# Padded and re-laid-out loads, a second issuing queue and a new load order in a DLRM tower kernel

## The diff under test

- Tables and W0 are padded and re-laid on the host so that they have 128 (tables A: 125 rows before; W0: 117) or 80 partitions (tables B: 79) and one long run for each partition; x0 has 60 rows in place of 59.
- x0 goes to DRAM as one tensor for each chunk, and the order of the shifts (which of the 3 row blocks and 7 steps holds which shift) is changed so that a load of `l0_right` reads 3 to 7 following rows as one run.
- Four small loads move to ScalarE's queue.
- SyncE's order: ids, W0, four banks of W1, the tables, the rest of W1 in two parts; before, it was tables, W1 in two parts, W0.
- TensorE waits for each bank of W1's low half in the first tile, not for all before the loop. VectorE splits 6 banks (4 before) and GpSimd 4; VectorE folds W0 (GpSimd before) and copies two of the four x0 quarters (one before), behind the splits.
- The plan of the second chunk is moved later, and its products start at bank 5 of the first tile.

```diff
@@ -39,8 +39,8 @@
...
 PA = RA // VA
-PB = -(-RB // VB)
-PAD_B = PB * VB - RB
+PB = 16 * -(-RB // (16 * VB))
+PA_PAD = 128
...
@@ -49,14 +49,14 @@
...
 N_BC = NS // BC
-SPREAD_AHEAD = 3
+SPREAD_AHEAD = N_BC
 NA_FIRST = 2 * GA
...
 P0 = ND * F
-ROWS = F + ND * NT0 - 1
+ROWS = F + ND * NT0
 N = 512
...
@@ -65,7 +65,11 @@
...
-LOADS = {1: (0, 2, 4, NT0)}
+LOADS = {1: (0, 3, NT0)}
+W1_PARTS = ((0, 2), (2, 4), (4, 7), (7, 10))
...
@@ -77,7 +81,7 @@
...
-NBANK_DVE = 4
+NBANK_DVE = 6
...
@@ -132,12 +136,11 @@
-EARLY = 2
-SECOND = Plan({(0, 1): (2,), (0, 3): (3,)},
-              {(0, 0): (0, 1), (0, 2): (2,), (0, 4): (3, 4), (0, 6): (5, 6)},
-              {(0, 1): (0,), (0, 3): (1,), (0, 5): (2, 3), (0, 7): (4,), (0, 9): (5,), (1, 1): (6,)},
-              {(0, 6): (0,), (0, 8): (1,), (1, 0): (2,), (1, 1): (3,), (1, 2): (4,), (1, 3): (5,), (1, 5): (6,)},
-              (1, 4), (1, 5), (1, 7))
+SECOND = Plan({(0, 5): (0,), (0, 7): (1,), (0, 9): (2, 3)},
+              {(0, 6): (0,), (0, 8): (1,), (1, 0): (2, 3), (1, 2): (4,), (1, 3): (5,), (1, 5): (6,)},
+              {(0, 9): (0,), (1, 1): (1, 2), (1, 3): (3, 4), (1, 5): (5,), (1, 6): (6,)},
+              {(0, 9): (0,), (1, 1): (1,), (1, 2): (2,), (1, 4): (3,), (1, 5): (4,), (1, 6): (5,), (1, 8): (6,)},
+              (1, 8), (1, 9), (1, 9))
 LATER = Plan({(0, 1): (0,), (0, 3): (1,), (0, 5): (2,), (0, 7): (3,), (1, 1): (4,), (1, 3): (5,), (1, 5): (6,)},
...
@@ -165,7 +168,7 @@
...
-WARM = (8, 24, 4, 2)
+WARM = (8, 28, 12, 2)
...
@@ -177,7 +180,7 @@
...
-    x0_rows = nc.dram_tensor("x0_rows", [ROWS, COLS], fp32)
+    x0_rows = [None] + [nc.dram_tensor(f"x0_rows{q}", [ROWS, WIDTH[q]], fp32) for q in range(1, Q)]
...
@@ -226,7 +229,7 @@
...
         l0_right_all = sb("l0_right", [128, NT0 * N])
-        l0_right = l0_right_all[0:P0, :].rearrange("p (t n) -> p t n", t=NT0)
+        l0_right = [l0_right_all[0:P0, 0:NT0 * w].rearrange("p (t n) -> p t n", t=NT0) for w in WIDTH]
         products_all = sb("products", [128, NT0 * N])
...
@@ -246,7 +249,7 @@
         w2_flat = w2_sb[:, :, :].rearrange("k j h -> k (j h)")
-        tab_a = w2_flat[0:PA, 0:NA * VA * D].rearrange("p (f v) -> p f v", f=NA)
+        tab_a = w2_flat[0:PA_PAD, 0:NA * VA * D].rearrange("p (f v) -> p f v", f=NA)
         tab_b = w2_flat[0:PB, NA * VA * D:NA * VA * D + NB * VB * D].rearrange("p (f v) -> p f v", f=NB)
...
@@ -254,8 +257,8 @@
...
         first_products = scaled[:, :, :, :].rearrange("p k i n -> p (k i n)")[0:P0, 0:NT0 * W_FIRST].rearrange("p (t n) -> p t n", t=NT0)
-        w0a_sb = products_all[0:P0, 2 * N:2 * N + NT0 * H].rearrange("p (t h) -> p t h", t=NT0)
-        w0b_sb = products_all[0:P0, 2 * N + NT0 * H:2 * N + 2 * NT0 * H].rearrange("p (t h) -> p t h", t=NT0)
+        w0a_sb = products_all[:, 2 * N:2 * N + NT0 * H].rearrange("p (t h) -> p t h", t=NT0)
+        w0b_sb = products_all[:, 2 * N + NT0 * H:2 * N + 2 * NT0 * H].rearrange("p (t h) -> p t h", t=NT0)
...
@@ -355,41 +358,36 @@
...
             sp.dma_start(ids_sb[:, :], a["ids"]).then_inc(ids_loaded, 16)
-            sp.dma_start(consts[:, :], a["consts"]).then_inc(consts_loaded, 16)
-            sp.dma_start(eye[:, :], a["eye"]).then_inc(eye_loaded, 16)
-            for k, (f0, f1) in enumerate(((0, NA_FIRST), (NA_FIRST, NA))):
-                sp.dma_start(tab_a[:, f0:f1, :], bass.AP(a["tables_a"].tensor, f0 * RA * D, [[VA * D, PA], [RA * D, f1 - f0], [1, VA * D]])
-                             ).then_inc(tab_a_loaded[k], 16)
-            sp.dma_start(tab_b, bass.AP(a["tables_b"].tensor, 0, [[VB * D, PB], [RB * D, NB], [1, VB * D]])
-                         ).then_inc(tab_b_loaded, 16)
-            for k, cols in enumerate((slice(0, NBANK // 2 * N), slice(NBANK // 2 * N, F * H))):
-                sp.dma_start(w1_sb[:, cols], a["w1"][:, cols]).then_inc(w1_loaded[k], 16)
             sp.dma_start(w0a_sb, a["w0a"]).then_inc(w0_loaded, 16)
             sp.dma_start(w0b_sb, a["w0b"]).then_inc(w0_loaded, 16)
-            sp.dma_start(bias[:, 0:3 + C1 + C2], a["bias"]).then_inc(bias_loaded, 16)
-            sp.dma_start(b1_rows[:, :], bass.AP(a["b1"].tensor, 0, [[0, 128], [1, H]])).then_inc(bias_loaded, 16)
+            for k, (n0, n1) in enumerate(W1_PARTS):
+                cols = slice(n0 * N, min(n1 * N, F * H))
+                sp.dma_start(w1_sb[:, cols], a["w1"][:, cols]).then_inc(w1_loaded[k], 16)
+                if k == 1:
+                    for i, (f0, f1) in enumerate(((0, NA_FIRST), (NA_FIRST, NA))):
+                        sp.dma_start(tab_a[:, f0:f1, :], a["tables_a"][:, f0:f1, :]).then_inc(tab_a_loaded[i], 16)
+                    sp.dma_start(tab_b, a["tables_b"]).then_inc(tab_b_loaded, 16)
...
-                at, w = 128 * CHUNKS[q][0], WIDTH[q]
+                w = WIDTH[q]
                 t0, t1 = LOADS.get(q, (0, NT0))[k:k + 2]
-                left, right = l0_left[:, q % 2, 0:w], l0_right[:, :, 0:w]
                 if k == 0:
-                    sp.dma_start(left, bass.AP(x0_rows, at, [[0, ND], [COLS, F], [1, w]])).then_inc(l0_loaded[q][0], 16)
+                    for delta in range(ND):
+                        sp.dma_start(l0_left[F * delta:F * (delta + 1), q % 2, 0:w], x0_rows[q][0:F, :]).then_inc(l0_loaded[q][0], 16)
                     if q >= 2:
...
                 for delta in range(ND):
-                    sp.dma_start(right[F * delta:F * (delta + 1), t0:t1, :],
-                                 bass.AP(x0_rows, (delta + ND * t0) * COLS + at, [[COLS, F], [ND * COLS, t1 - t0], [1, w]])
+                    sp.dma_start(l0_right[q][F * delta:F * (delta + 1), t0:t1, :],
+                                 bass.AP(x0_rows[q], (NT0 * delta + t0) * w, [[w, F], [w, t1 - t0], [1, w]])
                                  ).then_inc(l0_loaded[q][k], 16)
             sp.wait_ge(x0_kept, TURN)
-            for k, cols in enumerate((slice(W_FIRST, W_FIRST + WIDTH[1]), slice(W_FIRST + WIDTH[1], COLS))):
-                sp.dma_start(x0_rows[:, cols], x0[:, cols]).then_inc(x0_stored[k], 16)
             for q in range(1, Q):
-                if q <= 2:
-                    sp.wait_ge(x0_stored[q - 1], 16)
+                sp.dma_start(x0_rows[q][:, :], x0[:, 128 * CHUNKS[q][0]:128 * CHUNKS[q][1]]).then_inc(x0_stored[q], 16)
+            for q in range(1, Q):
+                sp.wait_ge(x0_stored[q], 16)
                 if q >= 3:
...
@@ -415,8 +413,6 @@
...
-            pool.wait_ge(w0_loaded, 32)
-            nc.gpsimd.tensor_tensor(w0_sb[:, :, :], w0a_sb, w0b_sb, ALU.add).then_inc(w0_folded, 1)
             for n in range(NBANK_DVE, NBANK):
...
@@ -431,10 +427,9 @@
...
                 if t == POOL_PAIRS[0]:
-                    pool.wait_ge(l0_loaded[1][0], 16 * (1 + ND))
-                if t in LOADS[1][1:]:
-                    pool.wait_ge(l0_loaded[1][LOADS[1].index(t)], 16 * ND)
-                nc.gpsimd.tensor_tensor(products[:, t, 0:WIDTH[1]], l0_left[:, 1, 0:WIDTH[1]], l0_right[:, t, 0:WIDTH[1]], ALU.mult
+                    pool.wait_ge(l0_loaded[1][0], 16 * 2 * ND)
+                    pool.wait_ge(l0_loaded[1][1], 16 * ND)
+                nc.gpsimd.tensor_tensor(products[:, t, 0:WIDTH[1]], l0_left[:, 1, 0:WIDTH[1]], l0_right[1][:, t, :], ALU.mult
                                         ).then_inc(pool_products_made, 1)
...
@@ -470,7 +465,10 @@
...
+            act.dma_start(consts[:, :], a["consts"]).then_inc(consts_loaded, 16)
+            act.dma_start(eye[:, :], a["eye"]).then_inc(eye_loaded, 16)
+            act.dma_start(bias[:, 0:3 + C1 + C2], a["bias"]).then_inc(bias_loaded, 16)
+            act.dma_start(b1_rows[:, :], bass.AP(a["b1"].tensor, 0, [[0, 128], [1, H]])).then_inc(bias_loaded, 16)
             act.wait_ge(warm_made, 1)
...
@@ -486,19 +484,20 @@
...
                                  ACT.Copy).then_inc(spread_made, 1)
-            nc.scalar.activation(spread[:, 1:, :].rearrange("k t (i j) -> k (t i) j", j=F),
-                                 bass.AP(eye, 0, [[128, ROWS], [1, ND * NT0], [1, F]]), ACT.Copy).then_inc(spread_made, 1)
-            for n in range(NBANK):
-                if n % (NBANK // 2) == 0:
-                    act.wait_ge(w1_loaded[n // (NBANK // 2)], 16)
-                cols = slice(n * N, min(n * N + N, F * H))
-                nc.scalar.activation(w1_hi[:, cols], w1_sb[:, cols], ACT.Copy).then_inc(w1_hi_made, 1)
-            act.wait_ge(small_kept, 1 + [f1 >= ROWS - F for _, f1, _, _ in GROUPS].index(True))
-            nc.scalar.activation(emb[:, F:ROWS, :], emb[:, 0:ROWS - F, :], ACT.Copy).then_inc(wrapped, 1)
+            nc.scalar.activation(spread[:, 1:, :].rearrange("k t (i j) -> k t i j", j=F),
+                                 bass.AP(eye, 0, [[128, ROWS], [1, NT0], [NT0, ND], [1, F]]), ACT.Copy).then_inc(spread_made, 1)
+            for k, (n0, n1) in enumerate(W1_PARTS):
+                act.wait_ge(w1_loaded[k], 16)
+                for n in range(n0, n1):
+                    cols = slice(n * N, min(n * N + N, F * H))
```

(53 more changed lines are left out.)

## The program it belongs to

```python
e = stack([tbl_f[ids[:, f]] for f in range(39)], axis=1)     # [1024, 39, 16]
# tables: 17 fields of 1000 rows, 7 of 1250, 11 of 12500, 4 of 125000 (16 floats a row)

def _cin_layer(X0, Xi, W, b):                                 # H = 128, F0 = 39
    Wr = W.reshape(H, F0_, Fi)
    return einsum('hjk,bjd,bkd->bhd', Wr, X0, Xi) + b[None, :, None]

Xi = e; res = []
for W, b in ((W0, b0), (W1, b1), (W2, b2)):                   # Fi = 39, 128, 128
    Xi = _cin_layer(e, Xi, W, b)
    res.append(Xi.sum(axis=2))
h = concatenate([concatenate(res, axis=1), dense_ctx], axis=1)
h = maximum(h @ W_top1 + b_top1, 0.0)
h = maximum(h @ W_top2 + b_top2, 0.0)
y = h @ W_top3
```

## The kernel as it stood

| what | value |
| --- | --- |
| median of 3 runs | 264.0 us (263.28 to 265.88) |
| profiled execution, span of its slowest core (5) | 262.3 us |
| spans of the other cores | 258.0 to 261.7 us |
| busy: PE, DVE, ACT, POOL | 197.6, 163.2, 125.3, 159.2 us |
| chain that ended last | DMA 31%, PE 24%, SPq 20%, DVE 19% |
| 16 DMA engines, mean over the span | 63 GB/s; fastest slice of 6.6 us: 310 GB/s |
| load of W2, 2,496 KB over 128 partitions, issue to landing | 13.5 us |

### Profiler output for the unedited kernel

How to read it: one execution, slowest core, us unless ns; L and a number is a source line. 1 busy time by engine, 2 the same in 40 slices (tenths; PEclk the granted TensorE clock), 3 DMA queues, 4 the chain that set the end, 5 groups by cost and what they waited for, 6 DMA issues and landing times.

```text
span 262.3 us, 3194 instructions; the slowest of 8 cores (258.0 to 262.3 us)
## 1 busy us (share of the span) xinstructions
PE 197.6 (75%) x936; PEld 160.9 (61%) x936; DVE 163.2 (62%) x442; ACT 125.3 (48%) x387; POOL 159.2 (61%) x151
## 2 busy tenths in 40 slices
PE   6270001994991019993899999989999999999996
PEld 6270001894870017781676888858888768887895
DVE  2165000688310069962999979999697999988201
ACT  2132000473030058480886578965577763778102
POOL 5771000069400019998599989999999998798100
PEclk9686555598598558999599999999999999999999
DMA  2431039500055511643002641005449500000000
GB/s 34 106 66 25 23 103 290 162 7 6 34 117 92 88 52 42 86 82 82 12 0 47 94 85 53 0 2 47 67 89 310 214 1 2 1 0 0 2 0 1
DMA packets 9206, 16.58 MB, mean 63 GB/s; under 512 B 1246, under 2 KB 5373, under 8 KB 8805
## 3 DMA queue, kind: packets, MB, share of 16 engines
q1 hardware_dynamic: 8709, 16.26, 26.8%
q0 software_dynamic: 480, 0.12, 0.8%
HBM read 15.96 MB, written 0.42 MB: 62 GB/s over the span
## 4 chain that ended last, share of the span: by engine, by line
DMA 31%; PE 24%; SPq 20%; DVE 19%; issue 3%; POOL 2%; ACT 0%; DVEq 0%; POOLq 0%
DMA l_right<-x_rows 22%; SPq L366 9%; DVE acc L729 8%; DMA b_rows<-in_b 6%; DVE products L680 5%; PE y_ps L882 5%; SPq L383 5%; PE y_ps L883 5%; PE y_ps L886 5%; PE y_ps L939 3%; DMA x_rows<-x_place 3%; SPq L363 2%; SPq L361 2%; DVE w_lo L650 2%; DVE products_lo L688 2%
## 5 line engine op out<-in xcount | busy, mean ns | idle before, releaser
L540 ACT ACTIVATE scaled<-y_ps,x_t 128x128 f32<-128x128 f32 x296 | 84.9, 377 | 35.2 <-PE y_ps L886 34.9
L729 DVE SCALAR_TENSOR_TENSOR acc<-y_ps,x_t,acc 128x128 f32<-128x128 f32 x296 | 83.0, 339 | 6.7 <-PE y_ps L886 6.3
L455 POOL TENSOR_TENSOR scaled<-scaled 128x512 f32<-128x512 f32 x58 | 80.6, 1389 | 10.6 <-ACT scaled L540 5.3
L882 PE MATMUL y_ps<-w_hi,x_hi 128*128 128x512 f32 (+1 forms) x160 | 68.1, 425 | 6.0 <-DVE acc L729 5.9
L883 PE MATMUL y_ps<-w_lo,x_hi 128*128 128x512 f32 (+1 forms) x160 | 63.5, 397 | 0.0
L886 PE MATMUL y_ps<-w_hi,x_lo 128*128 128x512 f32 (+1 forms) x160 | 63.2, 395 | 0.0
L882 PEld LDWEIGHTS y_ps<-w_hi,x_hi 128*128 128x128 f32 x160 | 30.9, 193 | 15.1 <-DVE acc L729 8.2
L680 DVE TENSOR_TENSOR products<-l_left,l_right 117x512 f32<-117x512 f32 (+1 forms) x25 | 22.0, 882 | 27.8 <-DMA l_right<-x_rows 27.8
L883 PEld LDWEIGHTS y_ps<-w_lo,x_hi 128*128 128x128 f32 x160 | 31.1, 194 | 6.7 <-issue 0.2
L886 PEld LDWEIGHTS y_ps<-w_hi,x_lo 128*128 128x128 f32 x160 | 30.8, 192 | 6.8
L530 ACT ACTIVATE products_hi<-products 117x512 fp32r<-117x512 f32 (+1 forms) x28 | 16.5, 594 | 27.4 <-DVE products L680 27.2
(11 more groups left out here) (113 smaller groups left out, 283.1 us busy)
## 6 DMA issues: line engine op xcount, KB each, us to landing
l_right<-x_rows SPq DMA_DIRECT2D x6, 546.0 KB
w_sb<-in_w SPq DMA_DIRECT2D x1, 2496.0 KB, 13.5
g_sb<-in_w SPq DMA_DIRECT2D x1, 1280.0 KB, 34.5
g_sb<-in_w SPq DMA_DIRECT2D x1, 1216.0 KB, 16.0
l_right<-x_rows SPq DMA_DIRECT2D x6, 156.0 KB
l_right<-x_rows SPq DMA_DIRECT2D x3, 273.0 KB
x_place<-in_wt SPq DMA_DIRECT2D x1, 768.0 KB, 18.5
l_left<-x_rows SPq DMA_DIRECT2D x3, 234.0 KB
```

The source lines that it names most:

```text
L455: nc.gpsimd.tensor_tensor(total, total, scaled[:, k, n, :], ALU.add).then_inc(pool_step, 1)
L540: end = nc.scalar.activation(scaled[:, g % 2, i, m * H:(m + 1) * H], y_ps[:, (NBANK * g + n) % YRING, m * H:(m + 1) * H], ACT.Copy, scale= ...
L729: nc.vector.scalar_tensor_tensor(into, y, x, into, ALU.mult, ALU.add).then_inc(stepped, 1)
L882: mm(out, hi, w1_hi[:, cols], start=True, stop=False)
```

## On the chip

Faster: a run takes 9.5% less time than it did.

The changed kernel takes 239.2 us (six runs, 238.2 to 240.2) against 264.2 us before: ratio 0.905, interval 0.900 to 0.910. The profiled execution spans 236.4 us on its slowest core, 1, and took 238.2 us. On cores 0 to 3 the median span is 235.1 us, on cores 4 to 7 it is 231.2 us.

A forecast was written before the change was run, and what follows sets the result against it. Loads were taken to bound the kernel until the long loop runs steadily. Head 52, loop 147 and tail 16 us sum to 215 us of span, 217 us of program time, range 207 to 232 us.

The forecast's parts named there:

- head of 52 us: Start of the kernel up to layer 1: the loop was to start at about 52 us, 22 us gained.
- loop of 147 us: The long loop, 172 us before: 138 us of matmuls and contractions at the fed rate, with slack taken as 147 us.
- tail of 16 us: The end of the kernel behind the loop: said to stay at 16 us.
- step on where the bytes land: Head: about 3.6 MB ahead of the last lookup, at 190 to 300 GB/s, land at 14 to 21 us.
- The read-back: Loop: read-backs in longer runs should halve from 16.3 and 19.8 us; the first then just meets the moved plan.
- the term for x0: Head: x0 complete near 38 us, with the splits of W1 ahead of VectorE's copies costing part of the gain.
- 13 us were forecast as unchanged: Head: the way from x0 complete to layer 1 stays 13 us, so the loop starts at about 52 us.
- Near 30 us was forecast: Head: nine lookup groups take some 15 us of VectorE, so the lookups end near 30 us.
- The matmul term: Loop: 564 matmuls and 16 contractions at the fed rate, 210 in 50 us, need 138 us.
- The 5 us set down for the read-back: Loop: the second read-back still holds VectorE some 5 us.
- The strongest way to the other side: Tables land no earlier, the later second-chunk plan starves the loop, both gains vanish: 267 us; slower was given 0.02.

## Afterwards

### Why the prediction was right in direction and wrong in size

The forecast was 217 us, 207 to 232 us, from a head of 52 us, a loop of 147 us and a tail of 16 us. The kernel took 239.2 us, and in its trace the three are 61.1, 159.7 and 15.7 us. So two terms were mis-sized: the head by 9 us, where the time at which x0 is complete was wrong, and the loop by 13 us, where the moved plan of the second chunk was taken to cost nothing.

**The main cause of the gain is the width of the loads.** With the tables back at 125 and 79 partitions and each x0 store cut into 59 rows and 1, all else as changed, the kernel took 265.2 us, as much as before (264.4 us) and 26 us more than the change (239.2 us). There the 553 KB of tables over 79 partitions landed 42.9 us after their issue, layer 1 began 18.6 us later, and tiles 0 and 1 took 8.4 us more.

This is the price of the three widths together, inside the changed kernel. The other edits together came out at nothing, because gains and losses met: two losses, of 9.5 and 10.9 us, are below, and everything behind tile 1 took 141.5 us with narrow and with wide loads, 10.2 us less than before. With the plan of before on the wide loads that part took 146.7 us, so about half of the 10.2 us goes with the later plan, and the rest with the other edits, which no run parts. The load order that the change names gave the slowest core nothing: with the tables first again the kernel took 239.5 us, though cores 4 to 7 ended 4.0 us earlier by the median.

The Trainium skill, "DMA: Bandwidth & Descriptors", "Why a DMA increments its semaphore by 16 and not by 1", says that a DMA is spread over the largest number of engines up to 16 that divides the slowest dimension of both its sides: by that rule 79 and 59 rows use one engine, 80 use 16 and 60 use 15. The traces agree for the tables: with the narrow loads, on core 6, the mean busy share of the core's 16 DMA engines was 0.06 from 40 to 47.4 us, while that load ran to its end, and one engine of 16 is 0.0625.

**The step on where the bytes land was right.** The tables were forecast to be there at 14 to 21 us; on core 5 tables B had landed by 19.3 us. On core 1, the slowest, TensorE's lookups began at 17.4 us and those of kind B at 25.4 us, 19.6 us earlier than before. The read-back also did what was forecast: its second half landed 16.6 us after x0 was complete in place of 36.0 us, VectorE's wait of 19.0 us for it is gone, and the stretch from 120 to 150 us rose from 92 to 127 matmuls.

**The first wrong step is the term for x0.** x0 was said to be complete near 38 us, with the splits of W1 in front of VectorE's copies costing "part of that". It was complete at 50.5 us. The splits alone held the copies for 9.4 us, because six of them took 9.48 us beside GpSimd's four and 3.69 us without them. With the copies moved ahead of the splits the kernel took 229.6 us, 9.5 us less. The Trainium skill, "SBUF — State Buffer", "Who interferes with whom", says that a VectorE instruction with two SBUF inputs contends with a GpSimd instruction that reads SBUF. The traces agree: both engines' splits are of this kind. With the last two loads of W1 held back (237.2 us) the slow one changed from core to core: VectorE took 9.48 us in the changed kernel, where GpSimd started its splits 0.8 us ahead, and 3.69 us on the five cores on which VectorE started 0.7 to 2.0 us ahead, where GpSimd took 6.4 to 7.8 us.

Part of the miss was covered by luck: from x0 to layer 1 13 us were forecast as unchanged, and it took 10.5 us.

**The lookups ended later than forecast on half the chip.** Near 30 us was forecast; VectorE's last lookup product ended at 28.8 us on core 5 but at 36.8 us on core 1. So of the 12.5 us by which x0 was late on core 1, 6.8 us lie ahead of the splits. On cores 0 to 3 VectorE started on results of TensorE long after they were there. On core 1 (timeline: start, busy, engine):

```profile
11.37 0.69 PE L778 MATMUL y_ps<-eye_bf,block_bf 128*125 128x128 bf16 x4 [0.22 <-DVE scaled L611]
...
16.44 0.75 DVE L611 TENSOR_SCALAR scaled<-y_ps,consts 125x512 f32<-125x512 f32 x1 [5.13 <-remote]
...
25.31 1.29 DVE L623 TENSOR_TENSOR products<-y_ps,pick_a 128x512 f32<-128x512 f32 x2 [8.12 <-remote]
```

The matmuls for `scaled` ended at 12.06 us and VectorE, with nothing else that the trace shows to wait for, took them at 16.44 us, 4.4 us late; ahead of 25.31 us it stood 8.12 us, on core 2 up to 12.0 us at once. The first lookup product was taken at 18.2 us on core 0 and at 24.2 to 25.3 us on cores 1 to 3; in the kernel before, the same cores took it at 13.3 to 13.9 us. Why stays open: neither loading the tables first (239.5 us) nor holding the last loads of W1 back until five lookup groups were kept (237.2 us) made these handoffs prompt on cores 0 to 3, where the first product was still taken at 21.6 to 25.5 and at 20.0 to 25.1 us. With the narrow loads it was taken there at 18.9 to 25.6 us, so the widths are not the cause either. GpSimd issues its 15 indirect loads until about 21.5 us; it does so on cores 4 to 7 too, which are prompt, and no run moved them. By the median, cores 0 to 3 end 3.9 us behind the others.

**The second wrong step is the loop.** Its 159.7 us were forecast as 147 us, with the plan of the second chunk taken as just right for faster loads and 5 us of stall for the read-back. Between the first two `x1_hi` (ScalarE's copies of layer 0's result, which bound tiles 0 and 1) it took 34.8 us, against 37.1 us before, though VectorE no longer waited for the read-back at all. The moved plan held them: it puts the chunk's products, splits and contractions into the second half of tile 0 and tile 1, where TensorE waited for VectorE's next split product 7 times, 10.2 us in all, and VectorE in turn for TensorE's banks, 11.7 us of the 21.3 us up to the second `x1_hi`. With the plan of before and the new loads the two tiles took 19.2 us, the whole loop about 149 us and the kernel 228.3 us, 10.9 us less than the change; 5.3 of the 15.6 us gained in tiles 0 and 1 were given back in the next eight tiles. The matmul term was a little short: the trace counts two matmuls for each of the 16 contractions, and with 596 in place of 580 the fed rate gives 142 and not 138 us. The 5 us set down for the read-back did not occur. So the plan was the error: a later plan was read as harmless because it fitted the landing times, while its cost lay in what it packed together.

**The lower clock behind the gap is a consequence of these waits.** The granted clock was 0.58 from 70 to 82 us, the stretch in which TensorE ended a wait of 5.5 us for a split product, and 0.72 from 73.6 us up to the second `x1_hi`. With 40 dummy matmuls in the gap it was 1.00 from there on and the stretch took 17.2 us in place of 21.3 us, but the dummies ran 3.6 us too long and the kernel took 238.8 us; with 20 the clock fell again, to 0.66 from 75.5 to 80 us, and the kernel took 238.5 us. With the plan of before it was 1.00 through both tiles without any. So up to some 4 of the 10.9 us may have come through the clock; the plan is what brought them.

The two wrong terms make up most of the miss: with both put right, the copies of x0 ahead of the splits and the plan of before, the fastest of four runs took 220.4 us, against 217 us forecast. That the head then met its forecast is again partly luck: in a trace of that kernel x0 is complete at 43.4 us and not at 38 us, since the late lookups remain, but layer 1 starts at 51.3 us, 7.9 us later and not 13 us. The strongest way to the other side had been a kernel of 267 us, with tables kept late by a bound that the DMA engines share and with a later plan that starves the loop. The first half did not happen; the second did in part, at 10.9 us.

### What to carry to other kernels

Look at a DMA's row count before its bytes: here 125, 79 and 59 rows in place of 128, 80 and 60, together, cost 26 us of 239 us. When faster loads let a schedule be rewritten, run the old one with the new loads as well: here it was 10.9 us better than the one made for them. Work that fills an idle engine is only free if nothing on the chain stands behind it in that engine's order, and here it ran 2.6 times slower (9.48 against 3.69 us) while the neighbour engine did the same.

### What the runs showed of the hardware beyond what was expected

- The six splits of VectorE took 9.48 us beside GpSimd's four and 3.69 us without; GpSimd's four took 5.29 us alone. The one that started 0.7 us or more ahead was held less: 6.6 us for GpSimd on all 8 cores of the changed kernel, 3.69 us for VectorE on five cores with the last loads of W1 held back, where GpSimd took 6.4 to 7.8 us. Where they started within 0.1 us of each other, either was the slow one.
- One load of 553 KB over 79 partitions needed 42.9 us from issue to landing, with other queued loads ahead of it, so at least 13 KB per us once it ran, and in its last 7.4 us the mean busy share of the 16 DMA engines was 0.06; the store of 118 KB from 59 rows before had taken 7.4 us, 16 KB per us.
- On cores 0 to 3 VectorE started on finished matmuls late between about 12 and 25 us, in the changed kernel (for instance 4.4 us late at 16.44 us, and it stood up to 12.0 us at once on core 2) and in its variants (first lookup product at up to 25.8 us, against 15.1 to 20.5 us on core 5). It was not explained.
